# Two chained LSTM scans with attention and a feed-forward block: fillers in another bank, seed copies spread over steps, side work moved, the opening reordered

## The chip, the cores and the metric

The kernel runs on one core of a Trainium2 chip. The metric is the device time of one execution in microseconds (us), lower is better. A core has five engines that run their own instruction streams and wait for each other through semaphores: TensorE (PE in the profile, its weight loads are PEld), VectorE (DVE), ScalarE (ACT), GpSimd (POOL) and SyncE (SP, which here only issues DMAs). TensorE writes to PSUM banks; VectorE and ScalarE read and write PSUM and SBUF.

## What is computed

Sixteen sequences of 128 steps with 128 features, in float32. A first LSTM, whose initial state is a condition row, runs over time; linear attention without softmax mixes its outputs and the result is added to x. A second LSTM with the same shapes runs over that, and a feed-forward block with ReLU is added to its input.

```python
x_proj = einsum('ntd,df->ntf', x, Wx) + b
def step(carry, xp_t):
    prev_h, prev_c = carry
    h_bar = xp_t + prev_h @ Wh
    i, f, o = sigmoid(h_bar[:, 0:H]), sigmoid(h_bar[:, H:2*H]), sigmoid(h_bar[:, 2*H:3*H])
    g = tanh(h_bar[:, 3*H:4*H])
    next_c = f * prev_c + i * g
    next_h = o * tanh(next_c)
...
x = x + attn(lstm(x, cond))                       # att = theta phi^T / sqrt(128), then att @ g
x = x + relu(lstm2(x, cond) @ W1 + b1) @ W2 + b2
```

## The kernel before

The two scans follow each other, 128 steps each, 256 in all. A step works on tiles of 128 features by 16 sequences. Sixteen steps (STEPS) make one pass of a loop over `i`; a pass has two halves of eight steps (CH). `s` counts steps in a pass, `p` is the half, `t` the step within the half, `c` the number of the half (16 halves in a scan). Layer 1 has a first pass, a loop of six and a last pass written out; layer 2 has a first pass written out and a loop of seven, that is fourteen halves.

What one step does, in order: PE multiplies the forget gate (`step`, L410, float32 in two passes) and then the gates g, i, o with the state split in two float16 parts (`passes`, L404, twelve small matmuls); ACT takes the sigmoid of f (L784), then g, i, o (L790, L793, L796); VectorE multiplies f by the cell (L970), scans (L973); ACT takes tanh of the cell (L799); VectorE writes the new state `ring` (L981), its high part `h_hi` (L983) and low part `h_lo` (L986). The next step's L410 waits for `ring`.

Everything else ("beside") is put into the gaps of these steps, in each engine's program order: an engine does its part of step `s`, then the beside work written for `s`. On PE the beside work of step `s` stands behind the matmuls that use state `s - 1` and ahead of those that use state `s`; on VectorE and ACT it stands behind the work that makes state `s`. The beside work of layer 1 is the transposes of x, the x projections of the next half, and attention products; of layer 2 it is the feed-forward block of the half before: `ffn_up` (L603) into `bankU`, `relu_block` on VectorE (L1078), `ffn_down` (L610) into `bankY`, and a final add (L1118).

Three things the change touches:

- Fillers. PE issues matmuls whose result nobody reads: `keep_warm` (L379, 512 columns, into `bankU` or `bankY`) and `add_zeros` (L390, 512 columns of zeros added to `bankV`, which first waits for `o_done` because ACT reads the o gate there). `WARM1` and `WARM2` give their number by `t`.
- Seeds. The bias of the gates g, i, o is kept as a tile (`seeds`), and ACT copies it into the PSUM columns of the next half (`seed`, L815): three copies in the step `t = 0`, counted by one increment of `seeded`; PE waits for that in the step `t = 1` ahead of the g pass.
- The opening, ahead of the first step: loads of x, condition, bias and weights, transposes, the scale of `Wh` (VectorE, L907 to L950), the split of `Wh` (`high_parts` on ACT, L747), and the first projections.

The relu blocks and their readers in the layer 2 loop:

```python
# VectorE, behind step(...)                 # PE, behind step(...)
if t == 2: relu_block(0); relu_block(1)     if t == 4: wait relu_done c*4+2; ffn_down(0); ffn_down(1)
if t == 3: relu_block(2); relu_block(3)     if t == 5: wait relu_done c*4+4; ffn_down(2); ffn_down(3)
```

Of the kernel before, what the change touches and what calls it, by code (L numbers as in the profile page):

```python
# [30 lines left out]
def build(nc, x, cond, l1_wx, l1_wh, l1_b, w_theta, w_phi, w_g,  # L31
          l2_wx, l2_wh, l2_b, f_w1, f_b1, f_w2, f_b2, out):
    f32 = mybir.dt.float32
    bf16 = mybir.dt.bfloat16
    f16 = mybir.dt.float16
    ALU = mybir.AluOpType
# [13 lines left out]
    WARM1 = [0, 0, 0, 0, 1, 3, 1, 3]  # L50
    WARM2 = [0, 2, 1, 1, 2, 2, 1, 1]
# [9 lines left out]
    with ctx:  # L61
# [19 lines left out]
        bias = [sb(f"bias{n}", [P, 4 * H]) for n in (1, 2)]  # L81
# [3 lines left out]
        w_halves = sb("w_halves", [P, 2])  # L85
# [29 lines left out]
        warm_x = sb("warm_x", [P, 512], bf16)  # L115
# [46 lines left out]
        bias1_cleared = sem("bias1_cleared")  # L162
# [6 lines left out]
        bias2_cleared = sem("bias2_cleared")  # L169
# [79 lines left out]
        def rest_of_first(g):  # L249
# [5 lines left out]
        PARTS = [2 + 3, 3 + 2]  # L255
# [9 lines left out]
        def _(sp):  # L265
            sp.dma_start(x_rows[:, 0, :], x_ctb[0]).then_inc(rows_loaded[0], 16)
            sp.dma_start(cond_rows[:], cond).then_inc(cond_loaded, 16)
            sp.wait_ge(bias1_cleared, 1)
            sp.dma_start(bias[0][0:1, :], l1_b.unsqueeze(0)).then_inc(bias1_loaded, 16)
# [59 lines left out]
        def _(pool):  # L329

            nc.gpsimd.memset(ident[:], 0.0).then_inc(ident_ready, 1)
# [8 lines left out]
            nc.gpsimd.memset(bias[1][:], 0.0).then_inc(bias2_cleared, 1)  # L340
            pool.wait_ge(bias2_cleared, 1)
            pool.dma_start(bias[1][0:1, :], l2_b.unsqueeze(0)).then_inc(weights2_loaded, 16)
# [10 lines left out]
        UP_BANKS = [bankU, cell, gbank, fbank[0]]  # L353
# [3 lines left out]
        def _(pe):  # L357
# [8 lines left out]
            def bias_gate(layer, p, g, start=False):  # L366

                return nc.tensor.matmul(gate_out(p, g), bias[layer][:, gate_cols(g)], ones[:],
                                        start=start or g == GF, stop=False, skip_group_check=True)
# [6 lines left out]
            def keep_warm(bank, n):  # L376
# [9 lines left out]
            def add_zeros(n, layer, count):  # L386

                pe.wait_ge(o_done[layer], count)
                for _ in range(n):
                    nc.tensor.matmul(bankV[:, :], zeros[:, 0:P], warm_x[:], start=False, stop=True,  # L390
                                     skip_group_check=True)

# [5 lines left out]
            def step(layer, s, count, o_parts=None, after_seeds=None):  # L398
# [3 lines left out]
                def passes(h, g, parts):  # L402
                    for part in parts:
# [8 lines left out]
                if after_seeds is not None:  # L412
                    pe.wait_ge(seeded, after_seeds)
# [15 lines left out]
            keep_warm(bankV, 6)  # L429
            pe.wait_ge(ident_ready, 2)  # L430
            pe.wait_ge(rows_loaded[0], 16)
            nc.tensor.transpose(bankU[:, 0:P], x_rows[:, 0, :], ident[:]).then_inc(x_transposed, 1)
            pe.wait_ge(cond_loaded, 16)
            nc.tensor.transpose(bankY[:, 0:NB], cond_rows[:], ident[0:NB, 0:NB]).then_inc(cond_transposed, 1)
            pe.wait_ge(consts_ready, 2)
            pe.wait_ge(bias1_loaded, 16)
            bias_gate(0, 0, GG, start=True)
            pe.wait_ge(wh1_loaded, 16)
            pe.wait_ge(h0_kept, 1)
            bias_gate(0, 0, GI, start=True)  # L440
            initial(0, GI)
            top_product(0, fbank[1][:, 0:P])
            initial(0, GG)
# [4 lines left out]
            nc.tensor.matmul(bankV[:, :], zeros[:, 0:P], warm_x[:], start=True, stop=True, skip_group_check=True)  # L448
            bias_gate(0, 0, GO)
            initial(0, GO)  # L450
# [31 lines left out]
            def beside1(i, s, first=False, last=False):  # L482
# [8 lines left out]
                if t == 0 and not (first and s == 0):  # L491

                    pe.wait_ge(rows_kept, i * 2 + (p + 1))
# [21 lines left out]
                if s == 5 and first:  # L515
                    pe.wait_ge(scale_made[1], 5)
                keep_warm(bankU, WARM1[t])
                if t in (3, 4):
                    for g in (SEEDED[0:2], SEEDED[2:3])[t - 3]:
                        pe.wait_ge(seeded, i * 2 + (p + 1))  # L520
                        pe.wait_ge(o_done[0], i * STEPS + (s + 1))
                        if last:
                            initial(1, g)
                        else:
                            project_gate(0, 1 - p, g, rhs(i, p))
# [4 lines left out]
                elif t not in (0, 3, 4) and not (first and s == 1):  # L530
                    add_zeros(1 + (t == 1), 0, i * STEPS + (s + 1))
# [617 lines left out]
```

## Time and profile before

| | us |
|---|---|
| median of 3 runs | 431.1 (426.72, 431.10, 431.11) |
| profiled execution, device time | 432.46 |
| its span, first to last instruction | 430.4 |
| PE busy | 390.7 (91%) |
| VectorE busy | 271.1 (63%) |
| ScalarE busy | 209.4 (49%) |
| mean granted TensorE clock | 0.968 |

The span runs from the first to the last instruction; 2.06 us of the device time lie outside it. Busy time of PE counts the fillers. The granted clock is 1 at the full TensorE clock (2.4 GHz) and 0.5 at its other level (1.2 GHz). State `n` below is the n-th write of `ring`, from 0 to 255; layer 2 begins with state 128.

### The profile page before, as it was taken

How to read it: one execution, taken by the hardware profiler on the slowest of the kernel's cores; microseconds unless marked ns; L12 is line 12 of the kernel's file. 1: busy time of each engine (PE TensorE's matmuls, PEld its weight loads, DVE VectorE, ACT ScalarE, POOL GpSimd, SP SyncE). 2: the span in 40 equal slices, each digit the busy share in tenths (PEclk: the TensorE clock that was granted, in tenths of full speed). 3: DMA queues.
4: the chain of work that ended last, by engine and by line, in shares of the span. 5: the costliest groups of instructions: out<-in, count | busy, mean ns of one | idle time of the engine just before them, and what ended most of it. 6: DMA issues, size and time to landing. Idle time of an engine off the chain costs nothing.

```text
span 430.4 us, 14450 instructions
## 1 busy us (share of the span) xinstructions
PE 390.7 (91%) x4744; PEld 297.4 (69%) x4828; DVE 271.1 (63%) x1697; ACT 209.4 (49%) x1450; POOL 7.8 (2%) x20
## 2 busy tenths in 40 slices
PE   8899999999999999999989988999889989899996
PEld 5776666666666666666679766777666777667775
DVE  5666666666666666666558666665666665666664
ACT  2656555555555555554356444444444444444442
POOL 7000000000000000000000000000000000000000
PEclk9999999999999999999699999888999988999989
DMA  5010111111011111100000000000000000000000
GB/s 180 11 20 6 17 20 18 18 18 17 3 16 18 18 18 18 17 3 12 14 14 2 26 21 7 13 18 18 18 6 12 18 18 18 18 6 12 18 18 13
DMA packets 11695, 8.19 MB, mean 19 GB/s; under 512 B 1097, under 2 KB 11129, under 8 KB 11674
## 3 DMA queue, kind: packets, MB, share of 16 engines
q1 hardware_dynamic: 10874, 6.17, 7.2%
q0 software_dynamic: 512, 1.22, 0.9%
q10 hardware_dynamic: 288, 0.52, 0.4%
q8 instruction: 12, 0.20, 0.2%
q14 instruction: 9, 0.07, 0.1%
HBM read 2.87 MB, written 1.05 MB: 9 GB/s over the span
## 4 chain that ended last, share of the span: by engine, by line
PE 74%; ACT 11%; DVE 8%; issue 6%; DMA 1%; SPq 0%; DVEq 0%; ACTq 0%
PE fbank L410 17%; PE bankV L390 9%; PE bankU L379 5%; PE bankU L603 5%; PE gbank L404 4%; PE bankY L610 4%; ACT fgate L784 4%; PE ibank L404 3%; PE bankV L404 3%; PE bankV L475 3%; PE gbank L373 3%; PE bankV L373 3%; DVE cell L973 3%; PE bankY L470 2%; DVE ring L981 2%
## 5 line engine op out<-in xcount | busy, mean ns | idle before, releaser
L410 PEld LDWEIGHTS fbank<-ring,whf 128*128 128x128 f32 x508 | 78.7, 193 | 70.2 <-DVE ring L981 64.9
L784 ACT ACTIVATE fgate<-fbank 128x16 f32<-128x16 f32 x254 | 46.5, 183 | 146.8 <-PE fbank L410 143.6
L410 PE MATMUL fbank<-ring,whf 128*128 128x16 f32 x508 | 98.9, 270 | 5.3 <-DVE ring L981 0.9
L970 DVE TENSOR_TENSOR scan<-fgate,cell 128x16 f32<-128x16 f32 x254 | 43.3, 171 | 85.0 <-ACT fgate L784 82.5
L981 DVE TENSOR_TENSOR ring<-cell,ogate_h 128x16 f32<-128x16 f32 x256 | 44.6, 174 | 41.7 <-ACT cell L799 41.6
L799 ACT ACTIVATE cell<-cell 128x16 f32<-128x16 f32 x256 | 43.0, 168 | 55.1 <-DVE cell L973 55.0
L973 DVE TENSOR_TENSOR_SCAN cell<-scan 128x32 f32<-128x32 f32 x256 | 59.5, 233 | 13.4 <-ACT scan L793 4.8
L390 PE MATMUL bankV<-warm_x,zeros 128*128 128x512 bf16 x169 | 59.3, 385 | 7.1 <-ACT ogate L796 6.0
L404 PE MATMUL ibank<-h_hi,wh_parts 128*128 128x16 f16 x508 | 62.1, 169 | 0.0
L404 PEld LDWEIGHTS gbank<-h_hi,wh_parts 128*128 128x128 f16 x508 | 51.2, 136 | 1.9 <-ACT seeds L810 0.3
L986 DVE TENSOR_TENSOR h_lo<-ring,h_hi 128x16 f16<-128x16 f32 x256 | 44.8, 175 | 8.7
L404 PE MATMUL gbank<-h_hi,wh_parts 128*128 128x16 f16 x508 | 49.8, 170 | 0.2 <-ACT seeds L810 0.2
L404 PE MATMUL gbank<-h_lo,wh_parts 128*128 128x16 f16 x508 | 49.4, 169 | 0.0
L404 PE MATMUL ibank<-h_lo,wh_parts 128*128 128x16 f16 x508 | 49.4, 169 | 0.0
L404 PE MATMUL bankV<-h_lo,wh_parts 128*128 128x16 f16 x508 | 49.4, 169 | 0.0
L404 PE MATMUL bankV<-h_hi,wh_parts 128*128 128x16 f16 x508 | 49.3, 169 | 0.0
L790 ACT ACTIVATE scan<-gbank 128x16 f32<-128x16 f32 x256 | 47.4, 185 | 3.0 <-PE gbank L373 1.3
L796 ACT ACTIVATE ogate<-bankV 128x16 f32<-128x16 f32 x256 | 46.9, 183 | 0.5 <-PE bankV L373 0.5
L793 ACT ACTIVATE scan<-ibank 128x16 f32<-128x16 f32 x256 | 46.4, 181 | 0.0
L404 PEld LDWEIGHTS ibank<-h_hi,wh_parts 128*128 128x128 f16 x508 | 43.5, 96 | 0.0
L983 DVE TENSOR_TENSOR h_hi<-cell,ogate_h 128x16 f16<-128x16 f32 x256 | 41.9, 164 | 0.0
L978 DVE TENSOR_TENSOR ogate_h<-ogate,unit_fill 128x16 f32<-128x16 f32 x256 | 41.5, 162 | 0.1
(194 smaller groups left out, 652.4 us busy)
## 6 DMA issues: line engine op xcount, KB each, us to landing
rows_t<-rows SPq DMA_DIRECT2D x16, 128.0 KB
x_rows<-in_x_dram SPq DMA_DIRECT2D x17, 64.0 KB
out_dram<-y_sb SPq DMA_DIRECT2D x16, 64.0 KB
xres<-x2T SPq DMA_DIRECT2D x15, 64.0 KB, 1.9
xin<-x2T SPq DMA_DIRECT2D x14, 64.0 KB, 1.8
w<-in_L_ffn_W_dram POOLq DMA_DIRECT2D x2, 256.0 KB, 4.0
wh<-in_L_cond_Wh_dram ACTq DMA_DIRECT2D x1, 256.0 KB, 2.8
wx<-in_L_cond_Wx_dram ACTq DMA_DIRECT2D x1, 256.0 KB, 3.8
```

The source lines that it names most:

```text
L390: nc.tensor.matmul(bankV[:, :], zeros[:, 0:P], warm_x[:], start=False, stop=True, skip_group_check=True)
L404: last = nc.tensor.matmul(step_out(p, t, g), wh_parts[layer][:, part, gate_cols(g)], h[:, (s - 1) % STEPS, :], start=False, stop=True, ski ...
L410: nc.tensor.matmul(step_out(p, t, GF), whf[layer][:], ring[:, (s - 1) % STEPS, :], start=False, stop=True, skip_group_check=True).then_inc ...
L784: nc.scalar.activation(fgate[:], fbank[p][:, NB * t:NB * t + NB], ACT.Sigmoid, scale=1.0 / Z_UNIT).then_inc(f_done[layer], 1)
L790: nc.scalar.activation(g_slots, shared_cols(p, GG)[:, NB * t:NB * t + NB], ACT.Tanh, scale=1.0 / Z_UNIT).then_inc(scan_inputs[layer], 1)
L793: nc.scalar.activation(i_slots, shared_cols(p, GI)[:, NB * t:NB * t + NB], ACT.Sigmoid, scale=1.0 / Z_UNIT).then_inc(scan_inputs[layer], 1)
L796: nc.scalar.activation(ogate[:], shared_cols(p, GO)[:, NB * t:NB * t + NB], ACT.Sigmoid, scale=1.0 / Z_UNIT).then_inc(o_done[layer], 1)
L799: nc.scalar.activation(tanhc, c_psum, ACT.Tanh).then_inc(h_inputs[layer], 1)
L970: nc.vector.tensor_tensor(out=fc_slots, in0=fgate[:], in1=c_psum, op=ALU.mult).then_inc(scan_inputs[layer], 1)
L973: nc.vector.tensor_tensor_scan(out=c_scan, data0=scan_mul, data1=scan_add, initial=0.0, op0=ALU.mult, op1=ALU.add).then_inc(c_ready[layer], 1)
L981: nc.vector.tensor_tensor(out=ring[:, s, :], in0=tanhc, in1=ogate_h[:], op=ALU.mult).then_inc(h_ready[layer], 1)
L986: nc.vector.tensor_tensor(out=h_lo[:, s, :], in0=ring[:, s, :], in1=h_hi[:, s, :], op=ALU.subtract).then_inc(lo_ready[layer], 1)
```

## The change

- Fillers: `add_zeros`, `warm_x` and the old `keep_warm` go. A new `fill(p, n)` issues `n` matmuls of 384 columns into columns 128 to 511 of `fbank[1 - p]`, with no wait. Their number by `t` is `FILL1` and `FILL2`; in the last half of layer 1 there is one more at `t` 2, 3, 4.
- Seeds: the copies are counted one by one. In layer 1 two are made at `t = 0` and one at `t = 1`, in layer 2 one each at `t` 0, 1, 2; PE waits for each ahead of the pass of its own gate.
- Side work moved. In the layer 2 loop the four relu blocks are made at `t` 2, 3, 4, 5, one each, and `ffn_down(2)` and `ffn_down(3)` wait for their own block. In the first pass of layer 1 the bias tiles are made at `s` 0, 1, 2 and copied at `s` 2, 3, 4; the layer 2 bias products go from `s = 7` to 5; the layer 2 scale is made from quarters and about two steps later. In the first pass of layer 2 the projections go from `s` 4, 5, 6 to 2, 3, the wait for `x2_first` goes from the head of step 2 to ahead of its o pass, and parts of `ffn_up` and of the bias go to later steps. At the end `ffn_up` comes ahead of the residual, into banks in another order.
- Opening: the bias rows are one partition (no clearing, contraction over one row), the bias load comes first on SP, the condition is loaded by GpSimd, PE has four fillers instead of six and another order, and the high part of `Wh` is made per gate (`high_of_first`).

```diff
-    WARM1 = [0, 0, 0, 0, 1, 3, 1, 3]
-    WARM2 = [0, 2, 1, 1, 2, 2, 1, 1]
+    FILL1 = [0, 4, 1, 2, 1, 4, 2, 4]
+    FILL2 = [2, 2, 1, 2, 2, 2, 3, 3]
...
+            def fill(p, n):
                 for _ in range(n):
-                    nc.tensor.matmul(bank[:, :], warm_w[:], warm_x[:], start=True, stop=True)
+                    nc.tensor.matmul(fbank[1 - p][:, P:4 * P], warm_w[:], warm_three, start=False, stop=True,
+                                     skip_group_check=True)
...
                 def passes(h, g, parts):
+                    if h is h_hi and 0 in parts and g in after_seeds:
+                        pe.wait_ge(seeded, after_seeds[g])
...
-                if after_seeds is not None:
-                    pe.wait_ge(seeded, after_seeds)
...
+                if x2_read:
+                    pe.wait_ge(x2_first, x2_read)
                 passes(h_hi, GO, (0, 1))
...
             pe.wait_ge(consts_ready, 1)
-            keep_warm(bankV, 6)
+            keep_warm(4)
+            pe.wait_ge(consts_ready, 2)
+            nc.tensor.matmul(bankV[:, :], zeros[:, 0:P], warm_four, start=True, stop=True, skip_group_check=True)
+            pe.wait_ge(bias1_loaded, 16)
+            bias_gate(0, 0, GO)
             pe.wait_ge(ident_ready, 2)
+            pe.wait_ge(cond_loaded, 16)
+            nc.tensor.transpose(bankY[:, 0:NB], cond_rows[:], ident[0:NB, 0:NB]).then_inc(cond_transposed, 1)
...
# layer 1, beside, on PE
-                if s == 1 and first:
-                    pe.wait_ge(o_done[0], 2)
-                    for g in SEEDED:
-                        bias_gate(0, 1, g).then_inc(bias_spread, 1)
...
+                else:
+                    fill(p, FILL1[t])
+                if last:
+                    fill(p, {2: 1, 3: 1, 4: 1}.get(t, 0))
+                    due = {3: (GG,), 5: (GI,), 7: (GO,)}
...
+                if first and s < 3:
+                    pe.wait_ge(o_done[0], s + 1)
+                    bias_gate(0, 1, SEEDED[s]).then_inc(bias_spread, 1)
...
-                elif t not in (0, 3, 4) and not (first and s == 1):
-                    add_zeros(1 + (t == 1), 0, i * STEPS + (s + 1))
...
# layer 2 loop on PE
-                    step(1, s, i * STEPS + s, after_seeds=i * 2 + (p + NCH + 1) if t == 1 else None)
                     c = i * 2 + p
+                    step(1, s, i * STEPS + s,
+                         after_seeds={SEEDED[t - 1]: c * 3 + (3 * NCH + t)} if t in (1, 2, 3) else {})
                     if t == 0:
                         pe.wait_ge(y_copied, c + 1)
-                        keep_warm(bankY, 2)
...
                     if t == 5:
+                        pe.wait_ge(relu_done, c * 4 + 3)
+                        ffn_down(2)
+                        fill(p, FILL2[t])
                         pe.wait_ge(relu_done, c * 4 + 4)
-                        ffn_down(2)
                         ffn_down(3).then_inc(y_ready, 1)
...
+                    if t != 5:
+                        fill(p, FILL2[t])
...
-                    if WARM2[t]:
-                        add_zeros(WARM2[t], 1, i * STEPS + (s + 1))
...
# ACT, layer 1 beside and layer 2 loop
-                if t == 0 and not (first and s == 0):
-                    seed(int(last), p)
+                if t < 2 and not (first and s < 2):
+                    seed(int(last), p, ((0, 1), (2,))[t])
...
+                if first and 2 <= s <= 4:
+                    keep_seeds(s - 2)
...
-                    if s % CH == 0:
-                        seed(1, s // CH)
+                    if s % CH < 3:
+                        seed(1, s // CH, (s % CH,))
...
# VectorE, layer 2 loop, behind step(...)
                     if t == 2:
                         dve.wait_ge(hidden_ready, c + 1)
-                        relu_block(0)
-                        relu_block(1)
-                    if t == 3:
-                        relu_block(2)
-                        relu_block(3)
+                    if 2 <= t < 2 + NJ:
+                        relu_block(t - 2)
```

## Rows read from the trace of the kernel before

**Rows 1.** Timeline, a quiet step: start, duration, engine, line, operation, [idle before].

```profile
58.32 0.18 DVE L981 TENSOR_TENSOR ring<-cell,ogate_h 128x16 f32<-128x16 f32 x1 [0.17 <-ACT cell L799]
58.55 0.30 PEld L410 LDWEIGHTS fbank<-ring,whf 128*128 128x128 f32 x2 [0.48 <-DVE ring L981]
58.98 0.18 ACT L784 ACTIVATE fgate<-fbank 128x16 f32<-128x16 f32 x1 [0.70 <-PE fbank L410]
59.04 0.19 PE L404 MATMUL bankV<-h_lo,wh_parts 128*128 128x16 f16 x2
59.87 0.17 DVE L981 TENSOR_TENSOR ring<-cell,ogate_h 128x16 f32<-128x16 f32 x1 [0.16 <-ACT cell L799]
```

**Rows 2.** Timeline, the step behind the seed copies, layer 1.

```profile
63.05 0.17 DVE L981 TENSOR_TENSOR ring<-cell,ogate_h 128x16 f32<-128x16 f32 x1 [0.16 <-ACT cell L799]
...
63.32 0.27 ACT L815 COPY bankV<-seeds 128x128 f32<-128x128 f32 x1
...
63.64 0.11 PEld L404 LDWEIGHTS gbank<-h_hi,wh_parts 128*128 128x128 f16 x2
...
64.72 0.17 DVE L981 TENSOR_TENSOR ring<-cell,ogate_h 128x16 f32<-128x16 f32 x1 [0.16 <-ACT cell L799]
```

**Rows 3.** Busy by stretch, layer 2: length, PE PEld DVE ACT POOL, clock, DMA.

```profile
265.50:268.90 3.40, 2.69 (x45) 2.05 (x44) 2.08 (x14) 1.57 (x13) 0.00 (x0) 0.98 0.04 10
268.90:272.30 3.40, 3.21 (x24) 2.88 (x24) 1.75 (x12) 1.60 (x12) 0.00 (x0) 0.51 0.16 48
```

**Rows 4.** Timeline of VectorE, states 160, 162, 248 and 250.

```profile
269.51 0.17 DVE L981 TENSOR_TENSOR ring<-cell,ogate_h 128x16 f32<-128x16 f32 x1 [0.16 <-ACT cell L799]
...
273.74 0.17 DVE L981 TENSOR_TENSOR ring<-cell,ogate_h 128x16 f32<-128x16 f32 x1 [0.16 <-ACT cell L799]
...
412.85 0.17 DVE L981 TENSOR_TENSOR ring<-cell,ogate_h 128x16 f32<-128x16 f32 x1 [0.17 <-ACT cell L799]
...
417.08 0.17 DVE L981 TENSOR_TENSOR ring<-cell,ogate_h 128x16 f32<-128x16 f32 x1 [0.16 <-ACT cell L799]
```

**Rows 5.** Timeline of VectorE, states 124, 127, 128 and 143.

```profile
207.57 0.17 DVE L981 TENSOR_TENSOR ring<-cell,ogate_h 128x16 f32<-128x16 f32 x1 [0.16 <-ACT cell L799]
...
213.85 0.17 DVE L981 TENSOR_TENSOR ring<-cell,ogate_h 128x16 f32<-128x16 f32 x1 [0.16 <-ACT cell L799]
...
217.85 0.17 DVE L981 TENSOR_TENSOR ring<-cell,ogate_h 128x16 f32<-128x16 f32 x1
...
242.59 0.17 DVE L981 TENSOR_TENSOR ring<-cell,ogate_h 128x16 f32<-128x16 f32 x1 [0.16 <-ACT cell L799]
```

**Rows 6.** Timeline, a wait ahead of L410 in layer 2's second step.

```profile
219.41 0.17 DVE L981 TENSOR_TENSOR ring<-cell,ogate_h 128x16 f32<-128x16 f32 x1 [0.16 <-ACT cell L799]
...
219.93 0.29 DVE L999 SCALAR_TENSOR_TENSOR x2T<-xT,bankV 128x128 f32<-128x128 f32 x1
...
220.27 0.30 PEld L410 LDWEIGHTS fbank<-ring,whf 128*128 128x128 f32 x2 [0.57 <-DVE x2T L999]
```

**Rows 7.** Timeline, relu blocks and down products in one half of layer 2's loop.

```profile
315.05 0.17 DVE L981 TENSOR_TENSOR ring<-cell,ogate_h 128x16 f32<-128x16 f32 x1 [0.16 <-ACT cell L799]
...
315.43 0.35 DVE L1078 TENSOR_SCALAR relu<-bankU,b 128x128 f32<-128x128 f32 x1
...
317.37 0.52 PEld L610 LDWEIGHTS bankY<-w,relu 128*128 128x128 f32 x4
...
317.81 0.21 PEld L390 LDWEIGHTS bankV<-warm_x,zeros 128*128 128x128 bf16 x2
```

**Rows 8.** Timeline, the opening and the first pass of layer 1.

```profile
1.07 0.48 DVE L890 MEMSET warm_x<- 128x512 bf16 x1
...
1.61 2.74 PE L379 MATMUL bankV<-warm_x,warm_w 128*128 128x512 bf16 x6 [1.61 <-DVE warm_x L890]
...
11.67 0.30 PEld L410 LDWEIGHTS fbank<-ring,whf 128*128 128x128 f32 x2
...
23.86 0.48 ACT L827 COPY seeds<-bankU 128x384 f32<-128x384 f32 x1 [0.99 <-PE bankU L546]
```

More of the change, by code:

```diff
@@ L366, in bias_gate @@
             def bias_gate(layer, p, g, start=False):
[L368 removed]
+                return nc.tensor.matmul(gate_out(p, g), bias[layer][:, gate_cols(g)], ones[0:1, :],
                                         start=start or g == GF, stop=False, skip_group_check=True)
@@ L514, in beside1 @@
                     project_gate(0, 1 - p, GF, rhs(i, p))
[L515 to L525, printed above, removed]
+                if first and s == 5:
+                    pe.wait_ge(weights2_loaded, 96)
+                    for k, g in enumerate(SEEDED):
+                        nc.tensor.matmul(bankU[:, k * P:(k + 1) * P], bias[1][:, gate_cols(g)], ones[0:1, :],
+                                         start=True, stop=True).then_inc(bias_spread, 1)
+                else:
[3 more added lines that the diff above has]
+                    due = {3: (GG,), 5: (GI,), 7: (GO,)}
+                elif first and p == 0:
+                    due = {3: (GG,), 4: (GI,), 5: (GO,)}
+                else:
+                    due = {3: (GG, GI), 4: (GO,)}
+                for g in due.get(t, ()):
+                    pe.wait_ge(seeded, t - 2 if first and p == 0 else i * 6 + (3 * p + 3))
+                    pe.wait_ge(o_done[0], i * STEPS + (s + 1))
+                    if last:
+                        initial(1, g)
+                    else:
+                        project_gate(0, 1 - p, g, rhs(i, p))
+                if first and s < 3:
+                    pe.wait_ge(o_done[0], s + 1)
+                    bias_gate(0, 1, SEEDED[s]).then_inc(bias_spread, 1)
                 if t == 6:
@@ L715, in _ @@
                             last.then_inc(x2_projected, 1)
-                    if WARM2[t]:
-                        add_zeros(WARM2[t], 1, i * STEPS + (s + 1))
+            pe.wait_ge(h_ready[1], T)
+            for j in range(NJ):
+                if j == NJ - 1:
+                    pe.wait_ge(hi_ready[1], T)
+                ffn_up(1, j, UP_BANKS[j]).then_inc(hidden_ready, 1)
             pe.wait_ge(xres_loaded[1], 16 * (ITER + 1))
@@ L721, in _ @@
             residual(xres[:, 1, :])
-            pe.wait_ge(hi_ready[1], T)
-            for j in range(NJ):
-                ffn_up(1, j, UP_BANKS[j]).then_inc(hidden_ready, 1)
             for j in range(NJ):
@@ L809, in keep_seeds, with seed @@
                 act.wait_ge(bias_spread, k + 1)
-                return nc.scalar.copy(seeds[0][:, k, :], shared_cols(1, SEEDED[k]))
-            def seed(layer, p):
-                for k, g in enumerate(SEEDED):
-                    last = nc.scalar.copy(shared_cols(1 - p, g), seeds[layer][:, k, :])
-                last.then_inc(seeded, 1)
+                nc.scalar.copy(seeds[0][:, k, :], shared_cols(1, SEEDED[k])).then_inc(seeded, 1)
+            def seed(layer, p, kinds):
+                for k in kinds:
+                    nc.scalar.copy(shared_cols(1 - p, SEEDED[k]), seeds[layer][:, k, :]).then_inc(seeded, 1)
             def beside1(i, s, first=False, last=False):
                 p, t = s // CH, s % CH
-                if first and s == 1:
-                    for k in range(3):
-                        last_kept = keep_seeds(k)
-                    last_kept.then_inc(seeded, 1)
-                if first and s == 7:
+                if first and s == 6:
                     act.wait_ge(bias_spread, 6)
@@ L888, in _ @@
         def _(dve):
-            nc.vector.memset(warm_w[:], 1.0)
-            nc.vector.memset(warm_x[:], 1.0).then_inc(consts_ready, 1)
-            nc.vector.memset(bias[0][:], 0.0).then_inc(bias1_cleared, 1)
+            nc.vector.memset(warm_w[:], 1.0).then_inc(consts_ready, 1)
             nc.vector.memset(ones[:], Z_UNIT)
```

196 lines of the change are left out of this document (95 added, 101 removed).

## The prediction

> **What bounds the kernel now.** I read the timeline of one quiet step first. State to state takes 59.87 - 58.32 = 1.55 us [rows 1], and each stage starts where the one before ends: L410 0.23 after the state began, the sigmoid of f at 0.66, then VectorE, the scan, tanh, the next state. PE has issued its last small matmul of the step 0.72 after the state and is through at about 0.77; the next L410 comes at 1.55 + 0.23 = 1.78. So PE has about 1.0 us a step for everything beside, and the chain through four engines sets the time, not PE's 91%. A kernel with 255 such spacings would need 395 us from the first state to the last. What the change can touch is what lies above 1.55 us a step, ahead of the first state and behind the last one.
>
> Then I went through VectorE's timeline state by state and looked for spacings above 1.55. Four kinds stand out.
>
> First, the step behind the seed copies: 64.72 - 63.05 = 1.67 [rows 2], 0.12 too long. The third copy ends at 63.59 and PE's g pass begins at 63.64, 0.59 after the state; in the quiet step it begins at about 0.36. This happens in 15 halves of layer 1 and in all 14 of layer 2's loop.
>
> Second, falls of the granted clock. In layer 2's loop, states 160 to 162 take 4.23 us, and so do 248 to 250, the first and the last of six such pairs [rows 4]; a pair with seeds takes 3.22 elsewhere, so a fall costs 1.0. During it the clock is 0.51, the lower of the two levels [rows 3]. What PE did before: it was busy 2.69 of 3.40 us, and its beside work there was that of `t` 6 and 7, one x projection and one filler each.
>
> Third, the change of layers. States 124 to 127 take 6.28 where 4.65 is normal, the clock being low there too, and 127 to 128 takes 4.00 [rows 5]. The 15 steps from 128 to 143 take 24.74 against 23.25, 1.5 too long; 0.6 of that is the wait for `x2_first` ahead of L410, which starts 0.86 after the state instead of 0.23 [rows 6].
>
> Fourth, the opening: the first L410 that uses a computed state starts only at 11.67 [rows 8].
>
> **The change part by part.** The sum is made against the profiled execution, 432.46 us (span 430.4 and 2.06 around it).
>
> *Fillers.* Work of 512 columns in layer 2's `t` 0 to 7 was 2 (`bankY`), 2, 1, 1, 2, 2, 1, 1; now it is 2, 2, 1, 2, 2, 2, 3, 3 of 384 columns. In columns, `t` 6 and 7 go from 512 to 1152 each, `t` 3 from 512 to 768, the others lose a quarter (`t` 0, 1, 2, 4 and 5). A filler of 512 columns adds about 0.21 (the two LDWEIGHTS of L390 in [rows 7], one filler apart, are 0.21 together), so one of 384 about 0.16; three at `t` 7 are 0.48 and end, with the projection, inside the 1.0 us. The stretch before a fall thus gets nearly as much beside work as the others, so the six falls should mostly go: 6.0 at most. I take 4.0, two falls left, because of the stall below; bounds 0 and 6.0.
>
> The Trainium skill, TensorE: Matmul & The Clock Gate, section "Why this matters for your kernels", puts throughput drops down to idle gaps of PE between bursts of matmuls and asks for no such gaps. The trace does not show that as the cause here: PE was busy 79% of the stretch ahead of the fall [rows 3]. By that rule fillers that leave no gap shorter than before would change nothing, the six falls would stay, and the sum would lose its 4.0.
>
> *Last half of layer 1.* Extra fillers at `t` 2, 3, 4 and the initial products spread over `t` 3, 5, 7 cover the stretch ahead of the fall there: 6.28 - 4.65 = 1.63 [rows 5], and 0.2 of the 4.00 behind it, where slow fillers still stand ahead of the last keys. I take 1.8, bounds 0 and 2.0.
>
> *Seeds.* Now the g copy ends 0.27 and the i copy about 0.34 after the state (63.32 is the third; they follow each other 0.2 apart), each ahead of its own pass. The third is made a step earlier than it is needed. 29 x 0.12 = 3.5 [rows 2]. The copy at `t` 1 stands ahead of the x tile's copy on ACT; together about 0.5, and ACT has 0.70 free ahead of the f sigmoid [rows 1], so it costs nothing; if that cover were gone it would be 15 x 0.1. Bounds 2.0 and 3.5.
>
> *First pass of layer 2.* The wait for `x2_first` goes behind the g and i passes: it ended 0.86 after the state [rows 6], and the o gate is not needed before tanh. 0.6 gained; the projections, bias and `ffn_up` that made PE overrun by 0.1 in some later steps are spread: 0.6 more. I take 1.2, bounds 0.6 and 1.5.
>
> *Opening.* Fillers start up to 0.48 earlier (the memset of `warm_x` ahead of them is gone; I take 0.4) and are four instead of six: 2.74 x 2 / 6 = 0.9 [rows 8]. Against it stand one bias product more ahead of step 1 and the load of x behind that of the bias on SP. L410 of 11.67 comes 1.0 earlier; bounds 0 and 1.75. The loads of GpSimd shift by one issue behind the condition, and PE comes to the attention weights only behind all projections of the first step. The layer 2 bias copy held ACT 0.99 + 0.48 ahead of the next f sigmoid [rows 8], where 0.70 is usual; at its new place the products are a step old, so 0.6 is gained (0 to 0.77). The bias tiles of layer 1 take three copies out of one step and put one each into three; I take 0 (bounds -0.5 and +0.5), since two of the new copies stand behind another copy on ACT. Opening together 1.6.
>
> *Relu blocks, the gain.* Two blocks in one gap hold VectorE 0.6 (the first starts 0.38 after the state and lasts 0.35 [rows 7]), a little over the gap. One each fits: about 0.05 a half, 14 x 0.05 = 0.7.
>
> *Relu blocks, the cost.* This is the largest term. Block 3 now stands behind state `t = 5` on VectorE. PE waits for it (`c * 4 + 4`) in the beside work of step 5, which stands ahead of the L410 that uses state 5. Until now every block that PE waited for was made one whole step earlier. PE's instructions behind a wait do not pass it: in [rows 6] L410 had its state at 219.41 and started when `x2T`, made by VectorE at 219.93 for 0.29, was there, 0.05 after its end. So at `t = 5`: block 3 starts 0.38 after the state, lasts 0.35, 0.05 to PE, then `ffn_down(3)`, 317.81 - 317.37 = 0.44 for two, 0.22 for one [rows 7]. L410 starts 0.38 + 0.35 + 0.05 + 0.22 = 1.00 after state 5 instead of 0.23: 0.77 lost, and nothing behind it makes that up, as the chain is serial. Behind the waiting instruction stand all of PE's work for step 6, for which ACT waits, then VectorE. Once a half, 14 halves: 10.8. Bounds 9.8 (if block 3 starts 0.07 earlier) and 12 (if the down product also waits for a weight load). Block 1 (waited for at `t` 4) and block 2 (`t` 5) end about 0.8 after the state too, but that is when PE gets there anyway, and 0.2 of its 1.0 us are free.
>
> *End.* `ffn_up` ahead of the residual: 0.1.
>
> Sum: 4.0 + 1.8 + 3.5 + 1.2 + 1.6 + 0.7 + 0.1 = 12.9 gained, 10.8 lost, 2.1 net: 430.4 us for a profiled execution. The median of the runs before stands 432.46 - 431.1 = 1.36 below the profiled one; carried over, 429.0. The run of 426.72 shows that executions of one kernel differ by as much as four falls.
>
> **The rivals.**
>
> *A. The stall is not paid*, because I have misread the order of block 3 and its reader, or it is covered. For it: nothing in the trace of before shows the new wait itself. Against it: the program order and [rows 6]. 429.0 - 10.8 = 418.2 (417 to 421).
>
> *B. The falls stay at about six*, because it is not the columns of `t` 6 and 7 that matter. For it: before the fall PE was busy 2.69 of 3.40 us, so more columns fill only 0.7 [rows 3]. Against it: falls came behind the thinnest stretch only, and layer 1's loop, whose beside work is denser, has none. 429.0 + 4.0 = 433.0 (431.5 to 435.4). The rule of the Trainium skill on gaps, TensorE: Matmul & The Clock Gate, section "Why this matters for your kernels", points to this case; this trace bears it out little.
>
> *C. The stall itself lets the clock fall, and the kernel is slower.* Place: layer 2's loop, `t` 5 to 7. PE now stands still from about 1.4 to 2.3 us after state 4 (down product and two fillers end, block 3 not there), a hole that no stretch of before has. If that brings a fall into every half, 14 x 1.0 instead of 2 x 1.0: 429.0 + 12 = 441. It decides from nine falls on (429.0 + 7 = 436, over 1% above 431.1). For it: that hole sits right where the falls came. Against it: the fillers of `t` 6 and 7 follow it at once. 437 (435.4 to 443).
>
> **How the numbers follow.** Forecast as summed 0.62, A 0.11, B 0.12, C 0.15. Predicted time 429.0, that of the forecast; its own range is 425.5 to 432.5 (falls left 0 to 5, opening from 0 to 3.0, stall 9.8 to 12). The range over the cases leaves out A and most of C: 425.0 to 436.0. A measurement of this kernel can tell about 1% from no change, so the bounds are 426.8 and 435.4. Faster: A 0.11 and a good sixth of the forecast, 0.11, together 0.22. Slower: C 0.15 and the edge of B, 0.01, together 0.16. Same: 0.62.
>
> **What would show it.** Right: in layer 2's loop the spacing from state `t` 5 to `t` 6 is 2.3 in all fourteen halves, PE (L610) idle ahead of it and released by VectorE's relu; the spacings behind the seeds are 1.55; states 124 to 127 take 4.65; pairs of 4.2 at `t` 0 to 2 are gone. Wrong: a spacing of 1.55 at `t` 6 (A, and the time is below 421), six or more stretches at clock 0.5 in layer 2 (B), or one in nearly every half (C). If the first L410 on a computed state is not ahead of 11.7, the opening's term is wrong; if the spacing at `t` 1 stays 1.67, that of the seeds.

## The result, and the profile after

The changed kernel takes 440.15 us in the median of 10 runs (438.21 to 441.6), the kernel before 431.13 (426.72 to 438.59). The ratio is 1.023, 95% interval 1.019 to 1.027: slower (whether by 2%, the interval leaves open), where 429.0 and no difference were forecast, and outside the range of 425.0 to 436.0. The profiled execution took 440.25 us, its span is 438.3. Before it was 430.4, so 7.9 us have to be found.

The head of the page after, with the clock in 40 slices of 11 us:

```profile
PE 410.2 (94%) x4981; PEld 302.0 (69%) x4981; DVE 272.7 (62%) x1697; ACT 206.9 (47%) x1452; POOL 7.8 (2%) x20
...
PEclk9999999999999999999999999999999999999999
```

No fall of the clock is left in the two loops of this execution, and still the kernel is slower. As before, the start times of the states on VectorE's timeline say where. Each row gives the time between two states, before and after:

| stretch | before | after | difference |
|---|---|---|---|
| span's start to state 8 (first half of layer 1) | 25.13 | 32.36 | +7.2 |
| 8 to 124 (loop of layer 1) | 182.44 | 181.25 | -1.2 |
| 124 to 143 (change of layers) | 35.02 | 31.76 | -3.3 |
| 143 to 255 (loop of layer 2) | 182.28 | 187.44 | +5.2 |
| 255 to the span's end | 5.55 | 5.49 | -0.1 |

The sum is 7.9. All of the loss lies ahead of state 8 and in layer 2's loop.

**Layer 2's loop.** The timeline of states `t` 5 and 6 of one half (VectorE and PE's weight loads), to be held beside the quiet step [rows 1]:

```profile
322.01 0.17 DVE L996 TENSOR_TENSOR ring<-cell,ogate_h 128x16 f32<-128x16 f32 x1 [0.16 <-ACT cell L819]
...
322.39 0.35 DVE L1091 TENSOR_SCALAR relu<-bankU,b 128x128 f32<-128x128 f32 x1
...
322.79 0.30 PEld L622 LDWEIGHTS bankY<-w,relu 128*128 128x128 f32 x2 [1.13 <-DVE relu L1091]
323.00 0.30 PEld L410 LDWEIGHTS fbank<-ring,whf 128*128 128x128 f32 x2
...
324.33 0.17 DVE L996 TENSOR_TENSOR ring<-cell,ogate_h 128x16 f32<-128x16 f32 x1 [0.16 <-ACT cell L819]
```

The relu block starts 0.38 behind the state and lasts 0.35, PE's down product is released 0.05 after its end, and L410 starts 0.99 behind the state. The next state comes 2.32 later instead of 1.55, in all 14 halves. This is the stall of the prediction to 0.01 us. In the list of waits, of the same stretch (engine, tile, line, what it waits for: total, times, longest), it stands by itself:

```profile
PEld bankY L622 <- DVE relu L1091: 15.9, 15, 1.1
```

Another spacing stands in no term of the prediction: the step to state `t` = 3 takes 1.74 (2.00 in the first half). PE's weight loads in the gap ahead of it, and the two states:

```profile
316.37 0.30 PEld L626 LDWEIGHTS bankY<-ident,xres 128*128 128x128 f32 x2
316.79 0.29 PEld L364 LDWEIGHTS fbank<-ones,bias 1*128 1x128 f32 x2
317.20 0.30 PEld L369 LDWEIGHTS fbank<-xin,wx 128*128 128x128 f32 x2
317.42 0.10 PEld L383 LDWEIGHTS fbank<-warm_w 128*128 128x128 bf16 x1
317.53 0.19 PEld L410 LDWEIGHTS fbank<-ring,whf 128*128 128x128 f32 x1
...
317.17 0.17 DVE L996 TENSOR_TENSOR ring<-cell,ogate_h 128x16 f32<-128x16 f32 x1 [0.17 <-ACT cell L819]
...
318.90 0.17 DVE L996 TENSOR_TENSOR ring<-cell,ogate_h 128x16 f32<-128x16 f32 x1 [0.17 <-ACT cell L819]
```

From the load of the residual's product to that of the bias product are 0.42, and from there to the projection's another 0.41. From the projection to the filler, both over 128 rows, are 0.22. The product over one row (`1*128`) seems to cost PE 0.2 on each side, so the gap overflows and L410 starts 0.36 behind the state instead of 0.23.

**The opening.** The first steps after, PE and VectorE:

```profile
9.73 0.17 DVE L996 TENSOR_TENSOR ring<-cell,ogate_h 128x16 f32<-128x16 f32 x1
...
12.84 0.79 PE L364 MATMUL fbank<-ones,bias 1*128 1x128 f32 x2
...
13.98 0.50 PEld L410 LDWEIGHTS fbank<-ring,whf 128*128 128x128 f32 x2 [0.22 <-issue]
...
15.52 0.17 DVE L996 TENSOR_TENSOR ring<-cell,ogate_h 128x16 f32<-128x16 f32 x1 [0.17 <-ACT cell L819]
...
30.87 0.39 PE L394 MATMUL bankY<-w_diag,ones 128*128 128x128 f32 x2
```

State 0 comes 0.77 earlier than before (10.50), the way that was forecast (1.0 for the L410 behind it). But the L410 of 11.67 [rows 8] stands at 13.98. The step to state 1 takes 5.79 against 2.49 before, and the next six 2.86, 3.37, 1.76, 2.35, 2.85 and 2.10. The column of the granted clock reads 1.00 here; the durations say otherwise. A pair of matmuls of 128 columns takes 0.63 to 0.79 until about 30, and 0.39 behind it: first TensorE's lower level (1.2 GHz), then the upper one (2.4 GHz). (In the kernel with eight fillers below, the column reads 0.50 from 15 to 25, and a pair takes 0.63 there too.) Before, the pairs fell from 0.63 to 0.39 between 9.0 and 9.9:

```profile
8.19 0.63 PE L373 MATMUL ibank<-xT,wx 128*128 128x128 f32 x2
...
9.88 0.39 PE L368 MATMUL fbank<-ones,bias 128*128 128x128 f32 x2
```

Up to state 7 the opening loses 7.9 (30.81 against 22.91). The step to state 8 gives 0.7 of it back: it takes 1.55 instead of 2.22, since the copy of the layer 2 bias that held ACT there before [rows 8] now comes earlier.

### The profile page after: what moved, and what is told of

Its sections match the earlier page's. It is cut to its first block, busy times and chain, and to the rows that moved or that the text cites. A ratio compares the mean times of both kernels' runs of the same rounds, so it can differ in the third digit from the quotient of the medians.

```text
span 438.3 us, 14906 instructions
## 1 busy us (share of the span) xinstructions
PE 410.2 (94%) x4981; PEld 302.0 (69%) x4981; DVE 272.7 (62%) x1697; ACT 206.9 (47%) x1452; POOL 7.8 (2%) x20
## 4 chain that ended last, share of the span: by engine, by line
PE 69%; DVE 17%; ACT 8%; issue 4%; DMA 1%; POOLq 0%
PE fbank L410 19%; PE fbank L383 9%; DVE cell L986 6%; DVE ring L996 4%; ACT fgate L801 4%; DVE scan L983 4%; ACT cell L819 4%; PE bankY L622 4%; PE bankU L615 4%; PE bankV L404 3%; PE ibank L404 3%; PE fbank L364 3%; PE gbank L404 3%; PE bankV L475 3%; PE fbank L369 3%
## 5 line engine op out<-in xcount | busy, mean ns | idle before, releaser
L383 PE MATMUL fbank<-warm_w 128*128 128x384 bf16 x535 | 126.1, 328 | 0.1
L410 PEld LDWEIGHTS fbank<-ring,whf 128*128 128x128 f32 x508 | 78.1, 192 | 68.1 <-DVE ring L996 61.8
L410 PE MATMUL fbank<-ring,whf 128*128 128x16 f32 x508 | 97.9, 268 | 12.7 <-DVE ring L996 8.8
L404 PEld LDWEIGHTS gbank<-h_hi,wh_parts 128*128 128x128 f16 x508 | 53.1, 139 | 0.0
L383 PEld LDWEIGHTS fbank<-warm_w 128*128 128x128 bf16 x535 | 43.4, 97 | 10.1 <-issue 0.7
```

Source lines behind the costliest of these rows:

```text
L383: nc.tensor.matmul(fbank[1 - p][:, P:4 * P], warm_w[:], warm_three, start=False, stop=True, skip_group_check=True)
L404: last = nc.tensor.matmul(step_out(p, t, g), wh_parts[layer][:, part, gate_cols(g)], h[:, (s - 1) % STEPS, :], start=False, stop=True, ski ...
L410: nc.tensor.matmul(step_out(p, t, GF), whf[layer][:], ring[:, (s - 1) % STEPS, :], start=False, stop=True, skip_group_check=True).then_inc ...
```

## The experiments

Theory 1: the stall costs 10.8, and one-row bias products cost the rest, in the loops by PE's stops, in the opening by holding the clock at its lower level. Rival 2: the four fillers instead of six ahead of the opening hold the clock down. Rival 3: the new order of loads does. The experiments were made on the changed kernel unless said otherwise; from each, the state times below are those of one profiled execution.

**The stall taken away.** All four relu blocks one step earlier, two each at `t` 2 and 3.

```diff
-                    if 2 <= t < 2 + NJ:
-                        relu_block(t - 2)
+                    if t == 2:
+                        relu_block(0)
+                        relu_block(1)
+                    if t == 3:
+                        relu_block(2)
+                        relu_block(3)
```

> The changed kernel with one part undone: the relu blocks of layer 2's loop are again made in pairs at t = 2 and t = 3; PE's waits stay as they are. Theory of the prediction: the step to t = 6 falls from 2.32 us to 1.55 in all fourteen halves, 10.8 us, less 0.7 for the pairs; 430 us. Rival: the 0.77 are paid elsewhere (the beside work of t = 5 and 6 overruns, or the clock falls again because the halves get another length); then 433 or more.

It takes 430.16 us. The step to `t` 6 is 1.55 in all halves, and states 143 to 255 take 176.63 instead of 187.44: 10.8 less, the predicted term. In the list of waits (the same stretch of this kernel) the wait for the relu is down to one:

```profile
PEld bankY L622 <- DVE relu L1091: 0.2, 1, 0.2
```

The two blocks in one gap lengthen the step to `t` 4 by 0.02. The opening is as slow as in the changed kernel (state 7 at 30.78 and 30.81), so the two losses are independent. Only the step to state 8 differs, 2.26 instead of 1.55, though nothing ahead of it was edited: in this execution the pairs fall from 0.63 to 0.39 one step later.

```profile
31.24 0.63 PE L394 MATMUL bankY<-w_diag,ones 128*128 128x128 f32 x2
```

**Bias tiles of 128 partitions again,** cleared ahead of their load, with x loaded ahead of the bias.

```diff
-        bias = [sb(f"bias{n}", [1, 4 * H]) for n in (1, 2)]
+        bias = [sb(f"bias{n}", [P, 4 * H]) for n in (1, 2)]
...
-            sp.dma_start(bias[0][:], l1_b.unsqueeze(0)).then_inc(bias1_loaded, 16)
             sp.dma_start(x_rows[:, 0, :], x_ctb[0]).then_inc(rows_loaded[0], 16)
+            sp.wait_ge(bias1_cleared, 1)
+            sp.dma_start(bias[0][0:1, :], l1_b.unsqueeze(0)).then_inc(bias1_loaded, 16)
...
-                return nc.tensor.matmul(gate_out(p, g), bias[layer][:, gate_cols(g)], ones[0:1, :],
+                return nc.tensor.matmul(gate_out(p, g), bias[layer][:, gate_cols(g)], ones[:],
```

> The changed kernel with one part undone: the bias tiles are again 128 partitions with zeros below the first row (so the first tile is cleared ahead of its load, and the load of x is issued ahead of it). Theory T: a bias product over one row (L364) makes PE stop about 0.2 us before and 0.2 us behind it, and the slow TensorE clock of the opening (float32 pairs of 0.79 us until state 8, 0.39 in the kernel before from 9.4 us on) comes from these products. Then state 8 falls from 32.4 us to 24 to 26, the steps to t = 3 in layer 2's loop from 1.74 to 1.55 to 1.60, and the time from 440 to about 429. Rival R: the slow opening comes from having four fillers in front instead of six, or from the new order; then only the steps to t = 3 and the first steps of layer 1's halves get shorter, state 8 stays at 30 or later, and the time is about 436.

It takes 432.18 us, 8.0 less. The step to `t` 3 in layer 2 is 1.55 in all halves (3.0 less in all; 0.4 is lost at `t` 0, so states 143 to 255 take 2.4 less). The loop of layer 1 takes 0.9 less, its steps behind the seeds 1.55 instead of 1.55 to 1.73. State 8 stands at 27.77 instead of 32.36, between the two expectations. The same gap of PE in this kernel:

```profile
323.07 0.30 PEld L631 LDWEIGHTS bankY<-ident,xres 128*128 128x128 f32 x2
323.29 0.30 PEld L369 LDWEIGHTS fbank<-ones,bias 128*128 128x128 f32 x2
323.51 0.30 PEld L374 LDWEIGHTS fbank<-xin,wx 128*128 128x128 f32 x2
```

0.22 apart: the same sums over 128 rows, 127 of them zero, are quicker by 0.4 us a product. In the opening PE's clock rises at 18, where it rose at 30:

```profile
16.07 0.63 PE L369 MATMUL ibank<-ones,bias 128*128 128x128 f32 x2
18.09 0.46 PE L374 MATMUL fbank<-xT,wx 128*128 128x128 f32 x2
18.55 0.38 PE L369 MATMUL bankV<-ones,bias 128*128 128x128 f32 x2
```

That is still later than before, so the one-row products are not all of the opening. This edit also changes the loads: the first bias product now waits 1.79 for its row, which it did not in the changed kernel, and state 0 comes at 11.00 instead of 9.73.

```profile
5.17 0.79 PE L369 MATMUL bankV<-ones,bias 128*128 128x128 f32 x2 [1.79 <-DMA bias<-in_L_cond_b_dram]
```

**64 rows instead of one,** to see whether it is the empty array or the change of rows. The edit is the one above with `[64, 4 * H]` and `ones[0:64, :]`.

> The changed kernel with bias tiles of 64 partitions (zeros below the first row), products over 64 rows. With one row the step to t = 3 of layer 2's loop is 1.74, with 128 rows 1.55. Theory S (PE stops around any product over fewer rows than its neighbours): 1.74 stays, the time is about 440. Rival: 64 rows run like 128, 1.55, and state 8 comes at about 28; 432.

It takes 442.76 us, no better than one row: 1.74 to `t` 3, 1.55 to 1.64 behind the seeds (one of 2.28), state 8 at 34.23. PE's timeline in the gap:

```profile
305.46 0.47 PE L631 MATMUL bankY<-ident,xres 128*128 128x128 f32 x2
305.86 0.48 PE L369 MATMUL fbank<-ones,bias 64*128 64x128 f32 x2
306.28 0.49 PE L374 MATMUL fbank<-xin,wx 128*128 128x128 f32 x2
```

0.40 and 0.42 apart again. So one row is not what costs; a product over fewer than 128 rows between products over 128 does, at 64 as at 1.

**One-row bias tiles alone,** in the kernel before.

```diff
-        bias = [sb(f"bias{n}", [P, 4 * H]) for n in (1, 2)]
+        bias = [sb(f"bias{n}", [1, 4 * H]) for n in (1, 2)]
...
-                return nc.tensor.matmul(gate_out(p, g), bias[layer][:, gate_cols(g)], ones[:],
+                return nc.tensor.matmul(gate_out(p, g), bias[layer][:, gate_cols(g)], ones[0:1, :],
```

> The kernel before with one part of the change alone: bias tiles of one partition (products over one row). Theory T: the opening's clock stays low as in the changed kernel and state 8 moves from 25.1 us to 30 or later; the steps with a bias product (t = 0 of layer 1, t = 2 of layer 2) take up to 0.2 us more, 2 to 5 us in all; the time is 438 to 444, against 431. Rival R: the opening is as before (state 8 at 25 to 26) and the time is 431 to 436.

It takes 467.7 us (430.29 for the kernel before beside it), far over the 438 to 444 that were expected. State 8 comes at 33.06, and behind it the clock falls again and again, in layer 1's loop too, which had no fall before. The clock in 40 slices, and busy time in one stretch (columns as in [rows 3]):

```profile
PEclk9996798699797799797889998889988888998889
...
36.00:40.00 4.00, 3.63 (x25) 3.24 (x26) 1.75 (x12) 1.61 (x11) 0.00 (x0) 0.50 0.25 42
```

Layer 1's loop takes 202.0 instead of 182.4, layer 2's 190.7 instead of 182.3. In the changed kernel, with its denser fillers, the same products bring no fall; that the fillers are what keeps it off was not tried by itself.

**One-row products in the opening alone.** The kernel with bias tiles of 128 partitions and its loads; only the eight bias products ahead of state 3 read one row of the tile.

```diff
-                return nc.tensor.matmul(gate_out(p, g), bias[layer][:, gate_cols(g)], ones[:],
+                return nc.tensor.matmul(gate_out(p, g), bias[layer][0:rows, gate_cols(g)], ones[0:rows, :],
...
-            bias_gate(0, 0, GO)
+            bias_gate(0, 0, GO, rows=1)
...
-                    bias_gate(int(last), 1 - p, GF)
+                    bias_gate(int(last), 1 - p, GF, rows=1 if first and s == 0 else P)
```

> The changed kernel with bias tiles of 128 partitions, as in the first experiment, but the eight bias products ahead of state 3 (four ahead of state 0, four in the first three steps) read one row of the tiles. The loads and every other product are those of the first experiment, whose state 8 started at 27.77. If these few products keep the clock at its lower level: the pairs of 128 columns stay at 0.63 or more until some 25 to 31 us and state 8 starts between 31 and 33. If the order of the loads did it: state 8 stays between 27 and 28.5. In the loops all steps as in the first experiment: 1.55 at layer 1's t = 1 and layer 2's t = 3, 2.32 at t = 6. In all 432 in the second case, 436 to 438 in the first.

It takes 436.39 us. State 8 moves from 27.77 to 31.96, the loops stay as they were with 128 rows. Nothing but these eight products differs, so they cost 4.2 us, with the loads of that kernel. Of these 1.5 come between states 3 and 7 (7.76 against 6.22), where no such product stands any more. PE's pairs in this kernel:

```profile
24.96 0.63 PE L374 MATMUL ibank<-xT,wx 128*128 128x128 f32 x2
25.99 1.59 PE L521 MATMUL bankU<-ones,bias 128*128 128x128 f32 x6
27.41 0.40 PE L374 MATMUL bankV<-xT,wx 128*128 128x128 f32 x2
```

The last of the eight stands in the step ahead of state 3; the clock stays low for several steps more and rises at 27, not at 18.

**Four fillers alone,** in the kernel before.

```diff
-            keep_warm(bankV, 6)
+            keep_warm(bankV, 4)
```

> The kernel before with four fillers of 512 columns at the head instead of six, nothing else changed (its bias tiles have 128 partitions, its loads their old order). It asks how much of the opening's loss comes from the fewer fillers alone. If the number of fillers decides when the clock rises: the pairs of 128 columns still take 0.63 or more behind 10 us, and state 8 starts between 26.5 and 28, as in the changed kernel with bias tiles of 128 partitions (27.77). If it was the new order of the opening that held the clock low there: the clock rises by about 10 as before and state 8 starts between 24 and 25.5. The loops should not change; falls may come more or less often.

It takes 433.67 us (434.58 for the kernel before beside it). State 8 comes at 26.23 instead of 25.13, and the pairs fall from 0.63 to 0.39 between 11.1 and 12.6, two us later than before. So the two fillers less cost 1.1 here, between what the two expectations said: rival 2 is a part, and a small one.

**Eight fillers ahead of the opening,** one-row tiles kept.

```diff
-            keep_warm(4)
+            keep_warm(8)
```

> The changed kernel with eight fillers of 512 columns in front instead of four. Theory T (one-row bias products keep the clock low): the clock stays low in the opening, state 8 moves by 0 to +1.7 us from 32.4, the time is 440 to 442. Rival R (too few fillers in front): the clock is up by about 9 to 10 us, state 8 comes at 25 to 26, the time is about 434.

It takes 436.66 us, 3.5 less, and state 8 comes at 28.71; both lie between the two expectations. State 0 comes at 8.66, since the clock is up by 4.2, but it does not last. The clock by slices, then pairs of the opening:

```profile
PEclk9579999999999999999999999999999999999999
...
9.33 0.48 PE L364 MATMUL fbank<-ones,bias 1*128 1x128 f32 x2
11.75 0.79 PE L364 MATMUL ibank<-ones,bias 1*128 1x128 f32 x2
...
19.68 0.63 PE L369 MATMUL ibank<-xT,wx 128*128 128x128 f32 x2
```

From about 11 the pairs take 0.79 again, and the steps are those of the changed kernel (2.72, 3.36, 1.77, 2.34, 2.85). More fillers ahead lift the clock early; with the one-row products behind them it fell, and with products over 128 rows (the last kernel below) it did not.

**The new fillers alone,** in the kernel before.

```diff
-                keep_warm(bankU, WARM1[t])
+                fill(p, FILL1[t])
...
-                        keep_warm(bankY, 2)
```

> The kernel before with the new fillers alone (fill with FILL1 and FILL2 in the place of the fillers in bankU, bankY and bankV of layer 1 and of layer 2's loop, one more at t = 2, 3, 4 of layer 1's last half; six fillers in front as before, split over both fbank tiles). Theory of the prediction: the falls of the clock in layer 2's loop (1.0 us each, six in the profile before) and the one at the end of layer 1 (1.8) are gone, seeds (1.67 behind them) and the rest stay; 431.1 - 1.0 x the falls of a usual run - 1.8, about 424. Rival (the falls went for another reason, the stall at t = 5 or the longer halves): three or more falls stay and the time is 428 or more.

It takes 422.94 us (the kernel before on that chip: 426.08 to 438.74 in 7 runs). No fall is left, states 143 to 255 take 176.27 instead of 182.28: 6.0, all six falls. The stretch ahead of the place where the clock fell before [rows 3], and that place; this kernel is there 3.4 earlier:

```profile
262.10:265.50 3.40, 3.26 (x50) 2.37 (x47) 2.11 (x14) 1.59 (x14) 0.00 (x0) 1.00 0.07 17
265.50:268.90 3.40, 3.40 (x43) 2.57 (x43) 1.95 (x14) 2.09 (x15) 0.00 (x0) 1.00 0.16 45
```

PE is busy 3.26 and 3.40 of 3.40, where it was busy 2.69 ahead of a fall. State 8 is here at 23.57, 1.6 earlier than before. State 0 comes at 9.84 instead of 10.50, though the six fillers ahead of the opening start at 1.61 as before and differ only in the bank they write: the pairs of 128 columns take 0.45 from 5.8 on already.

**A version that beats both.** Bias tiles of 128 partitions, the relu blocks as pairs, and six fillers ahead of the opening; then the same with eight, with the relu blocks one per step as in the change and only the last down product moved one step back:

```diff
-            keep_warm(4)
+            keep_warm(8)
...
                         fill(p, FILL2[t])
+                    if t == 6:
                         pe.wait_ge(relu_done, c * 4 + 4)
                         ffn_down(3).then_inc(y_ready, 1)
```

> The changed kernel with bias tiles of 128 partitions, relu blocks in pairs and six fillers in front, the number of the kernel before. Eight fillers with one-row products raised the clock by 4 us and it fell again at 11; with 128 partitions and four fillers it rose at 18. Theory T2 (both count: the fillers start the clock, the one-row products let it fall): the clock is up by 9.5 at the latest and stays, state 8 at 23 to 25, the time 416 to 420. Rival R2 (the new order of the opening leaves a wait for the bias load at 3 to 5 us that lets the clock down whatever stands around it): state 8 at 27 or later, time 421 or more.

> The changed kernel with bias tiles of 128 partitions, eight fillers in front, the relu blocks one per step as in the change, and the last down product one step later (t = 6), so that PE waits for block 3 a step after it was made. Theory: the step to t = 6 is 1.55, the clock is up by about 5 us and stays, state 8 at 22 to 24, no falls; 414 to 418, against 431 before. Rival: the later down product makes PE overrun at t = 6 (three fillers, a projection and it: 0.22 + 0.48 + 0.22 of 1.0 us), about 0.1 in each of 14 halves, or the clock falls in the opening as in the kernel with eight fillers and one-row products; 420 or more.

The first takes 419.56 us, with state 8 at 25.55 (23 to 25 were expected; the pairs fall to 0.39 only at 12.9). The second takes 415.66 in the median of 4 runs (415.16 to 416.0), 0.969 of the kernel before, interval 0.960 to 0.978. Of the 228 steps in its loops 215 take 1.54 to 1.56, state 8 stands at 21.80. PE's timeline ahead of state 1, to be held beside that of the changed kernel above:

```profile
9.18 0.39 PE L369 MATMUL fbank<-ones,bias 128*128 128x128 f32 x2
...
9.62 0.29 PE L415 MATMUL fbank<-ring,whf 128*128 128x16 f32 x2
```

The small product on state 0 (L415 here, L410 in the changed kernel) starts at 9.62, its counterpart there is loaded at 13.98.

## Why the prediction was wrong

The net forecast was 2.1 us gained; 7.9 were lost in the span. Term by term:

| term | forecast | measured |
|---|---|---|
| stall behind relu block 3 | -10.8 | -10.8 (pairs of relu blocks against the change) |
| falls of the clock in layer 2 | +4.0 | +6.0 (fillers alone) |
| last half of layer 1 and first pass of layer 2 | +3.0 | +3.3 (states 124 to 143) |
| seeds and the relu gain | +4.2 | about +4.2 (2.1 in layer 1 and 2.1 in layer 2, with 128 rows) |
| bias products over one row, in the loops | no term | -3.4 (0.9 in layer 1, 2.4 in layer 2) |
| opening | +1.6 | -7.2 |
| end | +0.1 | +0.1 |

Measured, that is 13.6 gained and 21.4 lost, 7.8 net; the span says 7.9.

**What held.** The largest term, the stall, was right in place, count and size. The seeds are gone as a stall: with tiles of 128 rows every step behind them is 1.55. States 124 to 127 take 4.65, as was said. Rival A is refuted by the 2.32, rival B by the missing falls. That the 440.15 lies in the range of rival C (435.4 to 443) is chance: its mechanism did not come.

**Rival C is refuted where it looked strongest.** Busy time over the steps ahead of the stall and over the stall itself (columns as in [rows 3]):

```profile
318.20:321.60 3.40, 3.30 (x44) 2.42 (x42) 2.56 (x16) 1.58 (x13) 0.00 (x0) 1.00 0.00 0
321.60:325.00 3.40, 2.56 (x35) 1.76 (x33) 2.04 (x13) 0.82 (x7) 0.00 (x0) 1.00 0.00 0
```

PE is busy 2.56 of 3.40 over the stall, less than the 2.69 ahead of a fall [rows 3], and the clock stayed at its upper level. What came before differs: here a stretch of 3.30 stands ahead. So the busy share of one stretch of PE did not tell whether the clock falls.

The Trainium skill, TensorE: Matmul & The Clock Gate, section "Why this matters for your kernels", puts drops down to idle gaps between bursts. It speaks of gaps longer than any in these loops, so no run here tries it. What the traces show is that falls come without such a gap (PE busy 2.69 of 3.40 ahead of one [rows 3]), and that a shorter one need not bring a fall: PE's weight loads stand still for about 1.1 in each half (15.9 in 15 waits), and none follows.

**The step that failed** is in *Opening*: the sum has no term for the bias products of PE, which went from 128 rows to one. It counts "one bias product more ahead of step 1", and of the bias tiles it prices the copies on ACT: "The bias tiles of layer 1 take three copies out of one step and put one each into three; I take 0 (bounds -0.5 and +0.5)". What one row does to PE was put at nothing without a reason, in the opening and in the loops. Two things follow from it. In the loops each such product takes PE about 0.4 more than a full one, in a gap of 1.0 us that the fillers had just filled: 3.4 us in all. In the opening they go with a clock that stays low longer: 4.2 for the eight products ahead of state 3 alone, 4.6 from the changed kernel to the one with 128 rows everywhere, although that one waits 1.79 for its bias.

The same section of the Trainium skill has a row on products over few rows, by which a single one over 32 rows takes as long as one over 128. If that held between other products too, the edit would cost nothing on PE, and the sum would stand as forecast. The trace shows that it does not hold there: in the gap above a product over 64 rows or one starts about 0.4 behind the one ahead, and the next another 0.4 behind it, where with 128 rows both are 0.22.

**The term for the fillers** failed too. It was forecast that two fillers less gain 0.9; in the kernel before they cost 1.1, with a clock that rises two us later. The forecast read the fillers as work ahead of the path, from [rows 8], and did not ask when the durations behind them fall from 0.63 to 0.39. The prediction's own sign shows it: the first L410 on a computed state starts at 13.98, not ahead of 11.7. Two parts of the term held: the fillers start 0.54 earlier (1.07 against 1.61), and the step to state 8 is 0.7 shorter, where 0.6 was forecast for the bias copy of layer 2. Of the 7.9 lost up to state 7, the two experiments that change one thing each account for 1.1 (fillers) and 4.2 (eight products); that the two add up was not tried.

**What stays open.** The other 2.6 up to state 7: the new order with one bias product more ahead of the first L410, and what the one-row products cost beyond the 4.2, were not taken apart. With 128 rows and four fillers the new order reaches state 7 at 26.22, 2.2 later than the old one with four (24.01), but there PE waits 1.79 for the bias. With six fillers the wait is 0.56 and the difference 1.1 (24.00 and 22.91). It may be that the wait holds the clock down; that is only argued.

Also open is why the one-row products go with a low clock. The stops on both sides do not show as idle time: the profile of the changed kernel has PE busy in all of the 20 us from 10 to 30. And 64 rows act like one, which speaks against the number of rows itself; it was not separated further. The profiles agree on the fact: with products over 1 or 64 rows and four or six fillers the pairs fell to 0.39 at 27 or later, in all five kernels; with 128 rows at 18 or earlier, in all six.

One execution of an opening is not sharp. Two kernels that are the same up to state 8 reach state 7 at 30.81 and 30.78, but state 8 at 32.36 and 33.04, and state 0 came 0.66 apart in two that differ in the fillers' bank. The 4.2 and the 4.6 stand well above that; the 1.1 hardly does.

## What to carry to other kernels

Price an edit on every engine that reads what it changes: a smaller tile that saves a memset and a copy also changes the matmuls that read it, and products over fewer rows than their neighbours can cost more than full ones with zeros. In the opening read the clock from the duration of one repeated form of matmul, find where it drops, and ask of each edit whether it moves that point. In a serial loop a wait for work made in the same step costs its whole length each time around; here one down product moved by one step was worth 10.8 us.

## What the runs showed of the hardware

- A float32 product of 128 columns over 1 or 64 rows, between products over 128, starts 0.42 (0.40) behind the one ahead, and the next 0.41 (0.42) behind it; with 128 rows both are 0.22.
- Such products go with a lower clock: 467.7 us and a mean granted clock of 0.883, with falls all through both loops, where they are the only change to the kernel before, and a clock that rises at 27 instead of 18, where only eight of them stand in the opening. Why is open.
- The granted clock can read 1.00 while a pair of 128 columns takes 0.79 or 0.63 instead of 0.39: in the openings of these profiles the durations told the level.
- With fillers of 384 columns in columns that nothing reads, the clock stayed at its upper level through both loops of the profiled execution, without one fall (176.27 instead of 182.28 from state 143 to 255, with the fillers alone).
